# First norm in halves, transposes of the identity in setup waits, another order in graph 0, and the last squares in PSUM, in a graph-attention kernel

### What is the reference?

```python
h = relu(layernorm(x))                                  # "first norm"
hW = h @ W                                              # the kernel's h
e = leaky_relu(hW@a1 [:, None] + hW@a2 [None, :], 0.2) * adj   # hW@a2 is "s2"
att = softmax(e, axis=2)
x = x + elu(att @ hW + beta * hW)                       # "x1"
g = relu(layernorm(x))                                  # "second norm"
q, k, v = g @ Wq.T, g @ Wk.T, g @ Wv.T
rel = adj.T * (q @ k.T)
rel = rel / norm(rel, axis=2)
x = x + rel @ v
```

### What was edited?

The scales of both norms are made from two more VectorE operations and two fewer GpSimd ones, and the first norm goes in two halves of two tiles, as the second did. In the setup TensorE transposes the identity into an unused bank where it waited. In step -1 the statistics of graph 2 move behind the scores of graph 0, the first s2 row is turned in a bank of its own and no longer waits for `h_lo`, and `G` is made in step 0, where the order of h, G and g is another. The load of `adj` goes ahead of those of Wq and Wk. In the last graph three of the four squares go to PSUM, and the output waits tile by tile.

```diff
-        s2_ps = ps_B[:, 0, :]
+        s2_ps, first_s2_ps = ps_B[:, 0, :], ps_C[:, 0, :]
+        WvT_ps = G_ps = ps_D[:, 1, :].rearrange("p (t c) -> p t c", t=CT)
+        idle_ps = ps_C[:, 1, 0:P]
...
 @block.gpsimd
-            def moments(mom, small, rstd, bias, tiles, ...):
-                wait(pool, normal_done, b.before)
-                pool.wait_ge(mom_done, b.now)
-                pool.tensor_scalar(small[:, 0, tiles], mom[:, tiles, 1], 1.0, EPS, ALU.mult, ALU.add)
-                pool.tensor_scalar(small[:, 1, tiles], mom[:, tiles, 0], -1.0, 0.0, ALU.mult,
-                                   ALU.add).then_inc(var_done, 1)
-                pool.wait_ge(var_done, b.now)
+            def scales(small, rstd, bias, half, moments_done, scales_done, normal_done, b):
+                tiles = two(half)
+                wait(pool, normal_done[half], b.before)
+                pool.wait_ge(moments_done[half], 3 * b.now)
                 pool.tensor_tensor(rstd[:, tiles], small[:, 0, tiles], minus_half[:, tiles], ALU.pow)
...
                 if last:
                     inverse_norm(last)
                 if coming:
-                    moments0(coming)
+                    scales0(0, coming)
+                    scales0(1, coming)
                 if cur:
                     residual(cur)
                 if nxt:
...
                     for t in range(NT):
                         scale_and_add_beta(t, nxt)
...
 @block.scalar
                 if t == 0:
                     act.wait_ge(s2_done, b.now)
+                    if b.index == 0:
+                        act.wait_ge(h_lo_done[1], b.now)
...
-                act.activation(squares[:, t, :], rel[:, t, :], ACT.Square).then_inc(squared[t], 1)
+                act.activation(rel_ps[t] if b.final and t else squares[:, t, :], rel[:, t, :],
+                               ACT.Square).then_inc(squared[t], 1)
...
 @block.vector
-            def statistics(src, bn, mom, tiles, bn_done, mom_done, rstd_done, b):
+            def statistics(src, bn, mom, small, half, moments_done, scales_done, b):
+                tiles = (2 * half, 2 * half + 1)
                 for t in tiles:
                     ins = dve.bn_stats(bn[:, t, :], src[:, t, :])
...
                 for t in tiles:
                     ins = dve.bn_aggr(mom[:, t, :], bn[:, t, :])
-                ins.then_inc(mom_done, 1)
+                ins.then_inc(moments_done[half], 1)
+                wait(dve, scales_done[half], 2 * b.before)
+                dve.wait_ge(moments_done[half], 3 * b.now - 1)
+                dve.tensor_scalar(small[:, 0, two(half)], mom[:, two(half), 1], 1.0, EPS, ALU.mult, ALU.add)
+                dve.tensor_scalar(small[:, 1, two(half)], mom[:, two(half), 0], -1.0, None,
+                                  ALU.mult).then_inc(moments_done[half], 1)
...
-                dve.tensor_tensor(sum_sq[:], squares[:, 0, :] if t == 1 else sum_sq[:], squares[:, t, :],
+                dve.tensor_tensor(sum_sq[:], rel_ps[t], squares[:, 0, :] if t == 1 else sum_sq[:],
                                   ALU.add).then_inc(sum_sq_done[t - 1], 1)
...
                 if last:
                     sum_norms(last)
-                if coming:
-                    statistics0(coming)
+                if coming and cur:
+                    statistics0(0, coming)
+                    statistics0(1, coming)
                 if last:
                     output(0, last)
                     output(1, last)
                 if nxt:
                     copy_s(0, nxt)
                     lower_h(0, nxt)
...
                     masked_max(0, nxt)
                     masked_max(1, nxt)
+                    if nxt.index == 0:
+                        statistics0(0, coming)
                     invert_sum(0, nxt)
...
                     invert_sum(3, nxt)
                     if nxt.index == 0:
-                        lower_G()
+                        statistics0(1, coming)
...
 @block.tensor
+            def keep_busy(n):
+                for _ in range(n):
+                    pe.transpose(idle_ps, ident[:], ident[:])
             pe.wait_ge(consts_made, 3)
+            keep_busy(24)
             pe.wait_ge(W_a_in, 3 * DMA)
...
             turn_weight(ps_A[:, 0, :], W_in).then_inc(turned, 1)
+            keep_busy(8)
...
             mm.then_inc(Wa_made, 1)
+            keep_busy(8)
...
                 for p in range(2):
-                    pe.wait_ge(h_lo_done[p], b.now)
+                    pe.wait_ge((h_lo_done if b.index else s_copied)[p], b.now)
...
+                first = cur and cur.index == 0
                 if cur:
                     turn_att(0, cur)
                     turn_att(1, cur)
-                if nxt:
+                if nxt and not first:
                     turn_h0(nxt)
                 if cur:
                     y_tile(0, cur)
+                    if first:
+                        turn_h0(nxt)
...
                     y_tile(3, cur)
+                    if first:
+                        make_G()
...
                     if nxt.index == 0:
                         make_WvT()
+                        keep_busy(10)
                         pe.wait_ge(W_ext_done, 1)
+                    if first:
+                        h_tile(2, nxt)
+                        h_tile(3, nxt)
                     h_tile(0, nxt)
                     h_tile(1, nxt)
                 if cur:
                     turn_g(cur)
-                if nxt:
+                if nxt and not first:
                     h_tile(2, nxt)
                     h_tile(3, nxt)
...
                     turn_s2(nxt)
                     if nxt.index == 0:
-                        make_G()
+                        keep_busy(32)
```

More of the change, by code:

```diff
@@ L162, in build @@
         x_in = sems("x_in", SLOTS)
-        bn0_done, mom0_done = sem("bn0_done"), sem("mom0_done")
-        var0_done, rstd0_done, bias0_done = sem("var0_done"), sem("rstd0_done"), sem("bias0_done")
-        h0_done = sem("h0_done")
+        moments0_done, scales0_done = sems("moments0_done", 2), sems("scales0_done", 2)
+        h0_done = sems("h0_done", 2)
         h0_turned = sems("h0_turned", CT)
@@ L179, in build @@
         x1_done = sem("x1_done")
-        bn1_done, mom1_done = sems("bn1_done", 2), sems("mom1_done", 2)
-        var1_done, rstd1_done, bias1_done = sems("var1_done", 2), sems("rstd1_done", 2), sems("bias1_done", 2)
+        moments1_done, scales1_done = sems("moments1_done", 2), sems("scales1_done", 2)
         g_done = sems("g_done", 2)
@@ L193, in build @@
         stored = sem("stored")
-        WvT_ps, G_ps = (bank.rearrange("p (t c) -> p t c", t=CT) for bank in (ps_D[:, 1, :], ps_C[:, 1, :]))
+        WvT_ps = G_ps = ps_D[:, 1, :].rearrange("p (t c) -> p t c", t=CT)
+        idle_ps = ps_C[:, 1, 0:P]
         def tiled(w):
@@ L213, in _ @@
             sp.dma_start(Wv_in, tiled(Wv)).then_inc(Wv_landed, DMA)
+            sp.dma_start(adj_sb[:], tiled(adj)).then_inc(adj_in, DMA)
             sp.dma_start(Wq_in, tiled(Wq)).then_inc(Wqk_landed, DMA)
             sp.dma_start(Wk_in, tiled(Wk)).then_inc(Wqk_landed, DMA)
-            sp.dma_start(adj_sb[:], tiled(adj)).then_inc(adj_in, DMA)
             def step(last, cur, nxt, later, coming):
@@ L240, in _, with scales0, scales1 @@
             pool.wait_ge(consts_made, 3)
-            def moments(mom, small, rstd, bias, tiles, mom_done, var_done, rstd_done, bias_done, normal_done, b):
-                wait(pool, normal_done, b.before)
-                pool.wait_ge(mom_done, b.now)
-                pool.tensor_scalar(small[:, 0, tiles], mom[:, tiles, 1], 1.0, EPS, ALU.mult, ALU.add)
-                pool.tensor_scalar(small[:, 1, tiles], mom[:, tiles, 0], -1.0, 0.0, ALU.mult,
-                                   ALU.add).then_inc(var_done, 1)
-                pool.wait_ge(var_done, b.now)
-                pool.tensor_tensor(rstd[:, tiles], small[:, 0, tiles], minus_half[:, tiles],
[L251 to L261, removed]
+            def scales(small, rstd, bias, half, moments_done, scales_done, normal_done, b):
+                tiles = two(half)
+                wait(pool, normal_done[half], b.before)
+                pool.wait_ge(moments_done[half], 3 * b.now)
+                pool.tensor_tensor(rstd[:, tiles], small[:, 0, tiles], minus_half[:, tiles],
+                                   ALU.pow).then_inc(scales_done[half], 1)
+                pool.wait_ge(scales_done[half], 2 * b.now - 1)
+                pool.tensor_tensor(bias[:, tiles], small[:, 1, tiles], rstd[:, tiles],
+                                   ALU.mult).then_inc(scales_done[half], 1)
+            def scales0(half, b):
+                scales(small0, rstd0, bias0, half, moments0_done, scales0_done, h0_done, b)
+            def scales1(half, b):
+                scales(small1, rstd1, bias1, half, moments1_done, scales1_done, g_done, b)
             def scale_and_add_beta(t, b):
@@ L302, in step @@
                 if cur:
```

(94 more changed lines are left out.)

### What did one profiled run look like?

The page is one execution under the profiler, slowest core; times in us unless marked ns, Lnnn a source line. Parts: engine busy times, 40 slices in busy tenths (PEclk is TensorE's granted clock), DMA queues, the critical chain, the costliest instruction groups (busy, mean ns, idle before and its releaser), DMA issues.

```text
span 521.4 us, 10263 instructions
## 1 busy us (share of the span) xinstructions
PE 499.2 (96%) x3547; PEld 464.5 (89%) x3547; DVE 391.1 (75%) x989; ACT 355.5 (68%) x707; POOL 312.5 (60%) x469
## 2 busy tenths in 40 slices
PE   4687999999999999999999999999999999999996
PEld 4587998989989898998989899998989999898985
DVE  4575787877778877777888777878877776867655
ACT  3556858677785866778586767858676785947642
POOL 2232774839477483938658393865839384573924
PEclk9987999999999999999999999999999999999999
DMA  8101011020201002020200202020020101001011
GB/s 287 36 1 40 2 47 36 3 80 2 82 1 51 32 2 82 1 82 1 60 23 2 82 2 82 0 73 12 1 81 2 41 2 40 2 1 41 2 41 41
DMA packets 18590, 19.54 MB, mean 37 GB/s; under 512 B 614, under 2 KB 18026, under 8 KB 18538
## 3 DMA queue, kind: packets, MB, share of 16 engines
q1 hardware_dynamic: 18538, 18.88, 11.4%
HBM read 10.49 MB, written 8.39 MB: 36 GB/s over the span
## 4 chain that ended last, share of the span: by engine, by line
PE 90%; ACT 3%; DVE 3%; POOL 1%; issue 1%; DMA 1%; DVEq 0%; ACTq 0%; POOLq 0%
PE ps_C L739 9%; PE ps_C L735 9%; PE ps_C L740 8%; PE ps_D L740 8%; PE ps_D L739 8%; PE ps_D L735 8%; PE ps_A L753 5%; PE ps_A L735 4%; PE ps_A L739 4%; PE ps_A L740 4%; PE ps_B L762 3%; PE ps_A L838 3%; PE ps_A L839 3%; PE ps_A L844 3%; PE ps_C L828 3%; PE ps_B L740 2%
## 5 line engine op out<-in xcount | busy, mean ns | idle before, releaser
L265 POOL TENSOR_SCALAR att<-att,row_inv 128x512 f32<-128x512 f32 x64 | 44.7, 698 | 134.9 <-DVE row_inv L530 134.9
L273 POOL TENSOR_TENSOR rel_lo<-rel,rel_hi 128x512 fp32r<-128x512 f32 x64 | 81.4, 1302 | 7.7 <-ACT rel_hi L393 7.6
L739 PE MATMUL ps_C<-h_lo,attT_hi 128*128 128x256 f32 x256 | 66.6, 293 | 0.1
L740 PE MATMUL ps_C<-h_hi,attT_lo 128*128 128x256 f32 x256 | 63.9, 280 | 0.0
L337 ACT ACTIVATE g<-x1p,bias,rstd 128x256 f32<-128x256 f32 x64 | 34.8, 591 | 40.7 <-POOL bias L253 40.7
L740 PE MATMUL ps_D<-v_hi,rel_lo 128*128 128x256 f32 x240 | 60.2, 283 | 0.0
L739 PE MATMUL ps_D<-v_lo,rel_hi 128*128 128x256 f32 x240 | 60.1, 283 | 0.0
L365 ACT ACTIVATE att<-e,minus_max 128x512 f32<-128x512 f32 x64 | 46.4, 725 | 16.6 <-DVE minus_max L524 16.6
L534 DVE TENSOR_TENSOR attT_lo<-ps_A,attT_hi 128x512 fp32r<-128x512 f32 x64 | 42.6, 686 | 15.6 <-ACT attT_hi L370 15.6
L739 PEld LDWEIGHTS ps_C<-h_lo,attT_hi 128*128 128x128 f32 x256 | 48.1, 188 | 2.5 <-DVE attT_lo L534 0.3
L740 PEld LDWEIGHTS ps_C<-h_hi,attT_lo 128*128 128x128 f32 x256 | 48.3, 189 | 0.0
(11 more groups left out here) (138 smaller groups left out, 1547.7 us busy)
## 6 DMA issues: line engine op xcount, KB each, us to landing
x_sb<-in_x SPq DMA_DIRECT2D x16, 512.0 KB, 4.7
out<-y_out SPq DMA_DIRECT2D x15, 512.0 KB, 3.2
adj_sb<-in_adj SPq DMA_DIRECT2D x1, 1024.0 KB, 8.2
out<-y_out SPq DMA_DIRECT2D x2, 256.0 KB, 2.2
w_stage<-in_L_gnn_W SPq DMA_DIRECT2D x1, 256.0 KB
w_stage<-in_L_gnn_Wv SPq DMA_DIRECT2D x1, 256.0 KB, 5.6
w_stage<-in_L_gnn_Wq SPq DMA_DIRECT2D x1, 256.0 KB, 5.1
w_stage<-in_L_gnn_Wk SPq DMA_DIRECT2D x1, 256.0 KB, 5.9
```

Of the source, the lines that this page charges most:

```text
L265: pool.tensor_scalar(att[:, t, :], att[:, t, :], row_inv[:, t:t + 1], 1.0, ALU.mult, ALU.mult).then_inc(scaled[t], 1)
L273: pool.tensor_tensor(rel_lo[:, t, :], rel[:, t, :], rel_hi[:, t, :].bitcast(F32), ALU.subtract).then_inc(rel_lo_done[t], 1)
L739: pe.matmul(dst, lhs[k][0], rhs[k][1], start=False, stop=False)
L740: mm = pe.matmul(dst, lhs[k][1], rhs[k][0], start=False, stop=k == n - 1)
```

### How long did it take before?

| what | value |
|---|---|
| time, median of 3 runs (lowest to highest) | 522.04 us (521.8 to 524.07) |
| time of the profiled execution | 523.2 us |
| its span | 521.4 us |

### What was expected?

The prediction took TensorE, 96% busy, to bound the kernel. Its sum: 522.0 + 1 (setup and graph 0) + 3.5 (other graphs) - 1.5 (end) = 525.0 us, range 517.0 to 530.0 us.

### Did it help?

The kernel now needs 3.0% more time.

| | before | changed |
|---|---|---|
| time, median (lowest to highest) | 521.92 us (521.66 to 524.07) | 537.53 us (536.94 to 538.14) |
| ratio, with its 95% interval | | 1.0295 (1.0266 to 1.0323) |
| time and span of the profiled execution | 523.2 and 521.4 us | 538.01 and 536.2 us |

The change made the kernel slower by 15.6 us, where 525.0 us was predicted. The page of the changed kernel, the lines that were shown of the page before: busy time by engine, slices, and the chain of waits that ended last.

A forecast was written before the change was run, and what follows sets the result against it.

The forecast's parts named there:

- The direction and the path: In every other graph: VectorE's added work partly fills its idle 0.38 us; the rest delays outputs, copies and h_lo, costing TensorE time.
- that term: Graphs other than graph 0: 0.2 to 0.3 us lost on TensorE per graph, over 14 graphs about 3.5 us.
- the 0.9: VectorE before the outputs, per graph: about 0.9 us more work, from small operations and a split aggregate.
- The slack: In a middle graph: h_lo ended at 258.35 us, 0.42 us before the TensorE product that waits for it.
- The setup and graph 0: Setup: first scaling some 3 us later; graph 0: about 2 us back from making G and h early; together about 1 us lost.
- The first score: Setup: halves, a held clock and the s2 row without its h_lo wait bring it forward from 22.15 us by 3.5 us.
- the first attention scaling: Setup, GpSimd: behind both halves of graph 2's scales, it moves from 25.08 us to about 28.5, some 3 us later.
- The first half of these: Setup, VectorE: the inserted first half of graph 2's statistics adds about 1.2 us ahead of the first attention scaling.
- The end: Last graph: last addition of squares, 1.50 us, halves out of PSUM; with finer output waits about 1.5 us is gained.
- The upper bound of 530 us: Whole kernel: the slow end of the forecast range of 517.0 to 530.0 us, with 525.0 us likeliest.

### Why was the prediction wrong?

The main cause: two small operations per half and norm, moved from GpSimd to VectorE, made VectorE's chain from elu (behind the attention product) to h_lo (the low part of the next graph's h) 1.31 us longer in a middle graph, and TensorE's product of g waits for h_lo. With these operations alone put back on GpSimd the kernel took 523.25 us in place of 537.53, the waits for h_lo (10.4 us in 13 places) were gone, and a step took 30.24 us in place of 31.28, as before the change.

- **The direction and the path were right.** The prediction said that VectorE's added work would delay the outputs and h_lo past TensorE's slack.
- **The step that failed is the size of that term**: it gave VectorE 0.9 us more before the outputs and TensorE 0.2 to 0.3 us of loss per graph, over 14 graphs 3.5 us in all. Measured are 1.68 us more and 1.06 us per graph, in 13 graphs, about 13 us in all (the product of g falls behind by 11.64 us from graph 1 to graph 12, and some 1.7 us lie in the steps ahead and behind). 0.78 us of the 1.68 came from the first norm (0.21 of it from the split alone, as the kernel with the operations back shows), 0.18 from the second half of the second norm, and 0.72 from its first half. There the first small operation took 0.97 us instead of 0.17; these 0.80 us are what the 0.9 lacked.
- **The sum of that term did not come out either.** 0.9 us less 0.38 us of idle time and 0.42 us of slack is 0.1 us per graph, not 0.2 to 0.3. With the long operation written as operations of one column, and so without the 0.80 us, a step grew by 0.35 us; that the estimate lies near this is partly luck, since the slack was smaller than read.
- **What the prediction did not see is the hold.** That operation, 128 x 2 in SBUF (the on-chip memory that the engines share), ended 0.02 to 0.04 us after GpSimd's additions of squares that ran beside it, in 15 of 15 graphs that have them. Written as operations of one column it took 0.15 us beside the same additions, and the kernel 528.67 us in place of 537.53. The Trainium skill has this in "SBUF — State Buffer", section "Who interferes with whom": VectorE and GpSimd share one pair of SBUF ports, a `tensor_scalar` in a 2-port mode needs it, and who comes second is blocked until the other's instruction ends. The trace agrees beside the additions and does not show it beside GpSimd's power of 128 x 4, where the same operation took 0.17 us within 1.01 us. The Trainium skill, "VectorE: DVE Perf Modes", section "What auto-detection actually checks", has the engine take the 2-port mode where a single source and the destination are in SBUF and their outermost dimensions of more than one element are both even or equal. Two columns meet that, and took 0.97 us; for one column, which took 0.15 us, the sentence does not decide.
- **The slack was a little smaller than read.** The prediction took 0.42 us from two rows, the end of h_lo and the start of the product. In the changed kernel the product starts 0.06 us after h_lo's end, and its first matmul, after the wait, takes 0.11 us more to the next (0.34 us in place of 0.23), which leaves 0.25. In the four kernels with small operations on VectorE the step grew by the chain's growth less 0.26 to 0.31 us.
- **The setup and graph 0 were put at +1 us (3 lost in the setup, 2 won in graph 0), and up to the product of g in graph 0 it was +1.42: close by luck.** The first score came 4.1 us earlier (3.5 forecast), the first attention scaling at 27.00 us (28.5 forecast), behind the statistics of graph 2, as the prediction had it. The first half of these, put at 1.2 us, cost 0.2: the last reciprocal came 3.9 us earlier where the score came 4.1 earlier. So TensorE had its first scaled tile 1.92 us later, and graph 0 won back 0.5 us of that, not 2, with 1.15 us spent waiting for h_lo, the cause above. In the trace with the small operations back on GpSimd the product of g in graph 0 began 0.06 us later than before. With the small operations back and GpSimd's scalings also put ahead of graph 2's scales, the time fell by a further 5.1 us, from 523.25 to 518.13, below the kernel before: the rest of the change, taken together, does bring time, and this order hid it; which of its parts brings how much was not tried. Not foreseen: in graph 0 TensorE was busy for 0.85 and 0.68 us in the 2 us stretches from 44 and from 46, the granted clock was 0.50 (1.2 of 2.4 GHz) from 48 to 50, and from the product of g to that of rel it took 7.70 us against 6.36 before. In the trace with the small operations back it took 6.16 us at a granted clock of 1.00; whether the clock fell because of the wait for h_lo is not shown.
- **The end was right**: put at -1.5 us, and from the product of rel of the last graph to the end it took 15.39 us against 16.93. The last addition of squares fell from 1.50 to 0.69 us with one operand in PSUM (the memory that TensorE writes); how much the finer output waits gave was not tried.
- **The upper bound of 530 us was too low for the same reason**: a term that counts 13 times needs bounds of its own, and 0.5 us more of it is 6.5 us.

### What carries over to other kernels?

Moving small operations from an engine with idle time to one with a higher busy share is judged by the chain that they join, in one graph, row by row: here an engine that was 75% busy had 0.4 us to spare where it mattered. An operation of 0.17 us is not that cheap where GpSimd adds 128 x 512 tiles beside it; one column in place of two removed the hold. And when statistics move behind other work, look for what stands behind their readers in the other engines' programs: two lines in GpSimd's order were worth 5 us.

### What did the runs show of the hardware?

- A 128 x 2 `tensor_scalar` on VectorE beside a 128 x 512 addition on GpSimd ended just after it: it took 0.60 to 1.00 us in the changed kernel and 0.97 to 1.28 us with the first norm's operations back on GpSimd, in place of 0.17. A 128 x 1 was not held (0.14 to 0.15 us), nor a 128 x 2 beside GpSimd's power (0.17 us). In the tail the same two engines meet: VectorE's additions of two SBUF operands took 1.19 to 1.50 us beside GpSimd's subtractions, and 0.68 to 0.69 us with one operand in PSUM. Whether that is the same hold no run separates.
- The granted clock read 1.00 in the setup before the change (14 to 17 us), yet products of 258 columns followed one another every 0.215 us, and every 0.12 us in the changed kernel, where TensorE had been given transposes to do before. In graph 0 of the kernel before, where the granted clock read 0.50 (44 to 47 us), such products also followed one another every 0.215 us. What the row says of a stretch ahead of its first drop is better read from the pitch of the matmuls, the time from one start to the next.

```profile
15.07 0.42 PE L740 MATMUL ps_A<-W_ext_hi,h0T_lo 128*128 128x258 f32 x1
15.29 0.42 PE L739 MATMUL ps_A<-W_ext_lo,h0T_hi 128*128 128x258 f32 x1
```

```profile
13.72 0.28 PE L772 MATMUL ps_A<-W_ext_hi,h0T_lo 128*128 128x258 f32 x1
13.84 0.28 PE L771 MATMUL ps_A<-W_ext_lo,h0T_hi 128*128 128x258 f32 x1
```

The first two rows are of the kernel before, the other two of the changed one, each the second and third of a run of such products.
